# Two cross-attention layers with feed-forward: packed inputs, preparation inside the attention programs, and blank matmuls in the first fill

### Which function is being tuned?

```python
x = x + L0_xattn(layernorm(x), ctx, ctx)   # q = LN(x; g, b) @ Wq + bq; k, v from LN(ctx)
    # out = softmax(q k^T * 8**-0.5) v; LN(sigmoid(qn @ Wg) * (out @ Wo + bo)) * ln_o_g + ln_o_b
x = x + L0_ffn(layernorm(x))
    # silu(x w1^T * s1) * (x w2^T * s2) -> gelu(h h1^T * s) -> gelu(h h2^T * s) -> h w3^T * s3
x = x + L1_xattn(layernorm(x), ctx, ctx)   # q @ w_q.T + b_q, ..., softmax, out @ w_o.T + b_o
x = x + L1_ffn(layernorm(x))               # relu(x @ W1 + b1) @ W2 + b2
```

### What was edited?

- The host hands over packed inputs: x and the context by partition, all small vectors as one array of columns and one of rows, and the weight matrices already transposed and put side by side. The output is stored by partition.
- `prepare` is gone. Its work is done in the first attention's programs, ahead of their steps: `open_scalar` issues the loads of the columns, the attention weights and the feed-forward weights, `open_gpsimd` writes the constants, `open_tensor` and `open_vector` fold the biases. The zeroing of qk_sets goes from GpSimd to the end of `open_vector`.
- The feed-forward weights land raw in the part of x's tile that holds tiles 12 to 63. They are split at the end of steps -1, 0 and 1 on ScalarE (high part) and VectorE (rest), in 3, 5 and 5 groups of 128 x 512. The x tiles of that place are loaded after the splits, at steps 0 and 2.
- x is loaded in four parts (tiles 0 to 3, 4 to 11, 12 to 23, 24 to 63) in place of two, the first ahead of the context on the same queue.
- In steps -3 to 1 of the first attention TensorE issues four matmuls of a zeroed 128 x 512 16-bit tile at four places of each step, into the unused PSUM bank of `ps_av`.
- Many calls of `wait` become `wait_ge` with the same count.

```diff
+SPLIT_STEPS = {-1: range(0, FF_FIRST), 0: range(FF_FIRST, 8), 1: range(8, FF_GROUPS)}   # 3, 13
...
+def open_scalar(nc, t, a, op, act):
+    act.dma_start(t.cols[:, :], a["cols"]).then_inc(op.l0_loaded, 16)
+    act.dma_start(t.wa[:, 0, :, :].rearrange("p n d -> p (n d)"), a["l0_weights"]).then_inc(op.l0_loaded, 16)
...
+    load_x(t, act, 1)
+    raw = t.x[:, FF_RAW_TILE * P:FF_RAW_TILE * P + FF_GROUPS * 512]
+    for n, (first, last) in enumerate(((0, FF_FIRST), (FF_FIRST, FF_GROUPS))):
+        act.dma_start(raw[:, first * 512:last * 512], a["ff_weights"][:, first * 512:last * 512]).then_inc(op.ff_loaded[n], 16)
+    act.wait_ge(op.ident_ready, 1)
+    act.wait_ge(op.chain, op.SCALED)
...
+def split_weights_hi(nc, t, op, act, j):
+    for g in SPLIT_STEPS.get(j, ()):
+        act.wait_ge(op.ff_loaded[0 if g < FF_FIRST else 1], 16)
+        nc.scalar.activation(t.w_hi[:, g, :], raw_weights(t, g), ACT.Copy).then_inc(op.hi_taken, 1)
+def split_weights_lo(nc, t, op, dve, j):
+    for g in SPLIT_STEPS.get(j, ()):
+        dve.wait_ge(op.hi_taken, g + 1)
+        nc.vector.tensor_tensor(t.w_lo[:, g, :], raw_weights(t, g), t.w_hi[:, g, :].bitcast(F32), ALU.subtract).then_inc(op.lo_taken, 1)
...
+def keep_streaming(nc, t, out, count):
+    for _ in range(count):
+        nc.tensor.matmul(out, t.blank[:, 0:P], t.blank[:, :], start=True, stop=True)
...
+def open_vector(nc, t, op, dve):
+    nc.vector.memset(t.v_by_head[:, :, :, :], 0.0).then_inc(op.chain, 1)
...
+    dve.wait_ge(op.l0_loaded, 32)
...
+    dve.wait_ge(op.bias_done, 1)
...
+    nc.vector.memset(t.qk_sets[:, :, :, :, :], 0.0).then_inc(op.chain, 1)
...
 # TensorE, first attention
+                def lead(j, count):
+                    if gated and -3 <= j < 2:
+                        keep_streaming(nc, t, ps_av[:, :], count)
                 def step(j):
                     half_step(j - 2, 0, j, 1)
+                    lead(j, 4)
...
+                    lead(j, 4)
                     half_step(j - 2, 1, j + 1, 0)
+                    lead(j, 4)
...
+                    lead(j, 4)
                     i = j + 3
...
 # ScalarE, end of a step
+                    if gated:
+                        split_weights_hi(nc, t, op, act, j)
+                        if j == 0:
+                            act.wait_ge(op.lo_taken, FF_FIRST)
+                            load_x(t, act, 2)
+                        if j == 2:
+                            act.wait_ge(op.lo_taken, FF_GROUPS)
+                            load_x(t, act, 3)
...
 # VectorE, end of a step
+                    if gated:
+                        if j == 1:
+                            open_rows(nc, t, op, dve)
+                        split_weights_lo(nc, t, op, dve, j)
...
+                if gated:
+                    load_x(t, sp, 0)
                 for j in range(-8, N + 5):
                     step(j)
```

More of the change, by code:

```diff
@@ L109, in front_measure @@
     last.then_inc(front.stats_chain, 1)
-    wait(dve, front.stats_chain, 2 * i + 1)
+    dve.wait_ge(front.stats_chain, 2 * i + 1)
     wait(dve, front.norm_ready, i + 1 - front.slots)
@@ L121, in front_spread @@
 def front_spread(nc, t, front, dve, i, s):
-    wait(dve, front.stats_chain, 2 * i + 2)
+    dve.wait_ge(front.stats_chain, 2 * i + 2)
     wait(dve, front.rstd_ready, i + 1 - front.slots)
@@ L128, in front_power @@
 def front_power(nc, t, front, pool, i, s):
-    wait(pool, front.spread_ready, i + 1)
+    pool.wait_ge(front.spread_ready, i + 1)
     wait(pool, front.norm_ready, i + 1 - front.slots)
@@ L136, in front_normalise @@
 def front_normalise(nc, t, front, dve, i, s):
-    wait(dve, front.rstd_ready, i + 1)
+    dve.wait_ge(front.rstd_ready, i + 1)
     wait(dve, front.in_t_done, i + 1 - front.slots)
@@ L146, in front_turn_in @@
 def front_turn_in(nc, t, front, pe, i, s, bank):
-    wait(pe, front.norm_ready, i + 1)
+    pe.wait_ge(front.norm_ready, i + 1)
     wait(pe, front.x_lo_ready, i)
@@ L155, in front_take_in @@
 def front_take_in(nc, t, front, act, i, s, bank):
-    wait(act, front.in_t_done, i + 1)
+    act.wait_ge(front.in_t_done, i + 1)
     wait(act, front.up_done, 4 * (i + 1 - front.slots))
@@ L381, in attention, with __init__, sem @@
-def attention(nc, t, layer, front):
+COLS = {name: n for n, name in enumerate(("bq", "bk", "bv", "ln_q_g", "ln_q_b", "ln_kv_g", "ln_kv_b", "b_q", "b_k", "b_v", "Wg"))}
+FF_GROUPS, FF0_GROUPS = 13, 11
+FF_FIRST = 3
+FF_RAW_TILE = 12
+SPLIT_STEPS = {-1: range(0, FF_FIRST), 0: range(FF_FIRST, 8), 1: range(8, FF_GROUPS)}
+class Opening:
+    def __init__(self, nc, ctx, scratch, ps):
+        def sem(part):
+            return ctx.enter_context(nc.semaphore(f"open_{part}"))
+        self.wide = scratch[:, 0:3, :]
+        self.ps = ps
+        self.piece_row = ctx.enter_context(nc.sbuf_tensor("piece_row", [P, PER_TILE], F32))
+        self.sums = ctx.enter_context(nc.sbuf_tensor("open_sums", [P, 2], F32))
+        self.l0_loaded = sem("l0_loaded")
+        self.l1_loaded = sem("l1_loaded")
+        self.ff_loaded = [sem(f"ff_loaded{n}") for n in range(2)]
+        self.ident_ready = sem("ident_ready")
+        self.zeros_ready = sem("zeros_ready")
+        self.chain = sem("chain")
+        self.bias_done = sem("bias_done")
+        self.hi_taken = sem("hi_taken")
+        self.lo_taken = sem("lo_taken")
+    CLEARED, COUNTED, WIDENED, BIASED, SCALED, VALUE_WIDE, SETS_ZERO = 1, 2, 3, 4, 5, 6, 7
@@ new lines, in load_x @@
+def load_x(t, eng, n):
+    first, last = (t.load_steps + [t.tiles])[n:n + 2]
+    eng.dma_start(t.x[:, first * P:last * P], t.x_in[:, first * P:last * P]).then_inc(t.tiles_loaded[n], 16)
+def open_scalar(nc, t, a, op, act):
+    act.dma_start(t.cols[:, :], a["cols"]).then_inc(op.l0_loaded, 16)
+    act.dma_start(t.wa[:, 0, :, :].rearrange("p n d -> p (n d)"), a["l0_weights"]).then_inc(op.l0_loaded, 16)
+    act.dma_start(t.rows[:, :, :].rearrange("p n d -> p (n d)"),
+                  a["rows"].rearrange("(a n) -> a n", a=1).to_broadcast([P, 4 * P])).then_inc(op.l1_loaded, 16)
+    act.dma_start(t.wa[:, 1, :, :].rearrange("p n d -> p (n d)"), a["l1_weights"]).then_inc(op.l1_loaded, 16)
+    load_x(t, act, 1)
[4 more added lines that the diff above has]
+    act.wait_ge(op.chain, op.SCALED)
@@ new lines, in open_gpsimd @@
+def open_gpsimd(nc, t, op, pool):
+    nc.gpsimd.memset(t.ident[:, :], 0.0).then_inc(op.zeros_ready, 1)
+    nc.gpsimd.memset(t.minus_half[:, :], -0.5)
+    nc.gpsimd.memset(t.blank[:, :], 0.0)
+    nc.gpsimd.memset(t.one[:, :], 1.0)
+    pool.wait_ge(op.zeros_ready, 1)
+    nc.gpsimd.affine_select(out=t.ident[:, :], in_=t.ident[:, :], compare_op=ALU.not_equal, fill=1.0,
+                            base=0, pattern=[[-1, P]], channel_multiplier=1).then_inc(op.ident_ready, 1)
+    nc.gpsimd.memset(t.shift[:, :, :], 0.0).then_inc(op.zeros_ready, 1)
@@ new lines, in open_tensor @@
+def open_tensor(nc, t, op, pe):
+    c = COLS
+    pe.wait_ge(op.l0_loaded, 32)
+    pe.wait_ge(op.chain, op.WIDENED)
+    for n, (weight, col) in enumerate(((0, "ln_q_b"), (1, "ln_kv_b"), (2, "ln_kv_b"))):
+        nc.tensor.matmul(op.ps[:, n:n + 1], t.wa[:, 0, weight, :], t.cols[:, c[col]:c[col] + 1], start=True, stop=True)
+    nc.tensor.matmul(op.ps[:, 3:4], op.wide[:, 2, :], t.cols[:, c["Wg"]:c["Wg"] + 1], start=True, stop=True).then_inc(op.bias_done, 1)
+    pe.wait_ge(op.chain, op.SCALED)
+    pe.wait_ge(op.ident_ready, 1)
@@ new lines, in keep_streaming, with open_value_rows @@
+def keep_streaming(nc, t, out, count):
+    for _ in range(count):
+        nc.tensor.matmul(out, t.blank[:, 0:P], t.blank[:, :], start=True, stop=True)
+def open_value_rows(nc, t, op, pe):
+    pe.wait_ge(op.chain, op.VALUE_WIDE)
+    pe.wait_ge(op.l1_loaded, 32)
+    for n in range(2):
+        last = nc.tensor.matmul(op.ps[:, span(n, P)], op.wide[:, n, :], t.wa[:, n, 3, :], start=True, stop=True)
+    last.then_inc(op.bias_done, 1)
+def open_vector(nc, t, op, dve):
+    c = {name: t.cols[:, n:n + 1] for name, n in COLS.items()}
+    s = float(HEAD_DIM) ** -0.5
+    nc.vector.memset(t.v_by_head[:, :, :, :], 0.0).then_inc(op.chain, 1)
+    dve.wait_ge(op.chain, op.CLEARED)
+    for b in range(PER_TILE):
+        c0 = PER_TILE * HEAD_DIM + b
+        nc.vector.memset(t.v_by_head[b * SEQ:(b + 1) * SEQ, :, :, c0:c0 + 1], 1.0)
+    dve.wait_ge(op.ident_ready, 1)
+    row_of = t.ident[:, :].rearrange("p (g c e) -> p g c e", g=GROUPS, c=4)
+    for b in range(PER_TILE):
+        nc.vector.tensor_reduce(out=op.piece_row[:, b:b + 1], in_=row_of[:, :, 0:PARTS, b], op=ALU.add, axis=AX.XY)
+    for n in range(2):
+        last = nc.vector.tensor_reduce(out=t.later[:, n:n + 1], in_=row_of[:, :, n + 1:, :], op=ALU.add, axis=AX.XYZ)
+    last.then_inc(op.chain, 1)
+    dve.wait_ge(op.chain, op.COUNTED)
+    for b in range(PER_TILE):
+        nc.vector.tensor_scalar(t.halves[:, b, :], op.piece_row[:, b:b + 1].to_broadcast([P, SEQ]), -1.0, None, ALU.mult)
+    dve.wait_ge(op.l0_loaded, 32)
```

(138 more changed lines are left out.)

260 lines of the change are left out of this document (43 added, 217 removed).

### What does the profiler show before the change?

The page is one execution under the profiler, slowest core; times in us unless marked ns, Lnnn a source line. Parts: engine busy times, 40 slices in busy tenths (PEclk is TensorE's granted clock), DMA queues, the critical chain, the costliest instruction groups (busy, mean ns, idle before and its releaser), DMA issues. The chain is left out here.

```text
span 1058.5 us, 33021 instructions
## 1 busy us (share of the span) xinstructions
PE 954.6 (90%) x12347; PEld 737.1 (70%) x12347; DVE 705.1 (67%) x1899; ACT 776.6 (73%) x1472; POOL 392.8 (37%) x601
## 2 busy tenths in 40 slices
PE   3299999999975999999999999689999999979998
PEld 3167777777754788888888788446767666757886
DVE  7337888888774676667666765335666655559995
ACT  3138878887774888888888888427777777758886
POOL 6477999999950000000000000154444445011110
PEclk9559999999997999999999999859999999999999
DMA  8512212211100000000000000012222211100112
GB/s 217 145 53 59 65 59 60 63 52 52 38 5 2 1 1 0 0 0 0 0 0 0 0 0 1 20 55 60 62 64 61 64 61 58 38 3 21 40 40 60
DMA packets 62549, 41.88 MB, mean 40 GB/s; under 512 B 26000, under 2 KB 51344, under 8 KB 62416
## 3 DMA queue, kind: packets, MB, share of 16 engines
q1 hardware_dynamic: 60192, 39.61, 12.5%
q0 software_dynamic: 352, 0.27, 0.3%
q10 hardware_dynamic: 1872, 0.14, 0.1%
HBM read 16.93 MB, written 4.19 MB: 20 GB/s over the span
## 5 line engine op out<-in xcount | busy, mean ns | idle before, releaser
L769 DVE TENSOR_REDUCE top<-ps_w 128x16 f32<-128x1024 f32 x128 | 156.7, 1224 | 150.9 <-PE ps_w L526 150.5
L912 PE MATMUL g_ps<-g_h_lo,w_hi 128*128 128x512 f32 x512 | 205.7, 402 | 0.0
L913 PE MATMUL g_ps<-g_h_hi,w_hi 128*128 128x512 f32 x512 | 201.8, 394 | 0.0
L1128 DVE TENSOR_TENSOR g_h_lo<-g_h,g_h_hi 128x512 fp32r<-128x512 f32 x192 | 132.6, 691 | 90.9 <-ACT g_h_hi L1076 86.9
L132 POOL TENSOR_TENSOR front_rstd<-front_spread,minus_half 128x4 f32<-128x4 f32 x32 | 33.4, 1043 | 402.1 <-DVE front_spread L125 402.1
L631 ACT ACTIVATE prob_t<-ps_w 128x1024 f32<-128x1024 f32 x128 | 131.0, 1024 | 50.9 <-PE ps_w L529 50.8
L526 PE MATMUL ps_w<-qk_sets,qk_t 32*64 32x256 f32 x2048 | 152.9, 410 | 4.1 <-DMA qk_sets<-qk_t 4.1
L529 PE MATMUL ps_w<-qk_sets,qk_t 32*64 32x256 f32 x2048 | 134.8, 378 | 1.0 <-issue 1.0
L1076 ACT ACTIVATE g_h_hi<-g_h 128x512 fp32r<-128x512 f32 x192 | 121.4, 632 | 18.7 <-DVE g_h L1138 14.7
L721 POOL TENSOR_SCALAR normed<-x_res,moments,rstd 128x128 f32<-128x128 f32 x128 | 104.7, 824 | 74.0 <-PE ps_turn L616 73.0
L912 PEld LDWEIGHTS g_ps<-g_h_lo,w_hi 128*128 128x128 f32 x512 | 96.8, 189 | 22.2
(11 more groups left out here) (180 smaller groups left out, 2124.4 us busy)
## 6 DMA issues: line engine op xcount, KB each, us to landing
qk_sets<-qk_t SPq DMA_DIRECT2D x256, 64.0 KB, 1.9
ctx_in<-in_ctx SPq DMA_DIRECT2D x32, 128.0 KB, 2.5
ctx_in<-in_ctx_t SPq DMA_DIRECT2D x32, 128.0 KB, 2.7
out_x<-x_res SPq DMA_DIRECT2D x16, 256.0 KB, 2.3
raw_mid<-in_L_ffn_h_w SPq DMA_DIRECT2D x2, 1024.0 KB, 15.7
shift<-pieces SPq DMA_DIRECT2D x128, 16.0 KB, 2.6
x_res<-in_x SPq DMA_DIRECT2D x2, 512.0 KB, 8.4
raw_up<-in_L_ffn_w_w SPq DMA_DIRECT2D x2, 256.0 KB, 8.5
```

The source lines that it names most:

```text
L769: nc.vector.tensor_reduce(out=top[:, i % 2, half, :], in_=bank_pair(half).rearrange("p (a q) -> p a q", q=SEQ), op=ALU.max, axis=AX.X).the ...
L912: nc.tensor.matmul(out, w_hi, x_lo, start=first and w_lo is None, stop=False)
L913: return nc.tensor.matmul(out, w_hi, x_hi, start=False, stop=last)
L1128: nc.vector.tensor_tensor(h_lo[level][:, o, :], h[:, o % 2, :], h_hi[level][:, o, :].bitcast(F32), ALU.subtract).then_inc(lo_ready[level], 1)
```

### How fast was the old version?

| what | value |
|---|---|
| median of 3 runs (lowest to highest) | 1061.77 us (1061.74 to 1063.26) |
| the profiled execution: its own time, its span | 1060.35 us, 1058.5 us |
| busy share: PE, DVE, ACT, POOL | 90%, 67%, 73%, 37% |
| mean granted TensorE clock | 0.951 |
| HBM read, written | 16.93 MB, 4.19 MB |
| x load of 512 KB, issue to landing (median of two) | 8.4 us |

### What was predicted before the run?

Load waits and preparation were taken to bound the opening, GpSimd and half-clock TensorE the fill. From 1061.8 us: minus 20 start, plus 3 splits and load, minus 4 blanks, minus 0.5 store gives 1040 us, range 1029 to 1052.

### What happened to the run time?

New time over old: 0.9853, so faster.

The changed kernel takes 1046.9 us (median; 1042.14 to 1048.49) against 1061.76 us before: ratio 0.9853, 95% interval 0.9817 to 0.9889, or 14.9 us less. The profiled execution took 1048.49 us with a span of 1046.7 us, 11.8 us under the span before; it was the longest of the four executions of this kernel, while the profiled execution of the kernel before was 1.4 us under its median, so that the pair of profiles shows 3 us less than the medians do.

The account below looks back on a forecast made before the run.

Parts of the forecast that it names:

- The start: Opening of the first attention: without transposes, PSUM splits and load waits, first bn_stats near 19 us, minus 20 us.
- The two terms of the fill: Fill of the first attention: plus 3 us for weight splits and an x load, minus 4 us for the blank matmuls.
- Splits and an x load in the fill: Mostly steps 0 and 1: thirteen weight splits each on VectorE and ScalarE, and step 0's x load, add 3 us.
- The blanks: Fill: clock rises after one or two steps of blank matmuls; steps 0 and 1 halve their real work, minus 4 us.
- The packed store: End of the kernel: storing the output packed gives perhaps 0.5 us.
- The way to a slower kernel: Fill: clock stays 0.50 despite blanks, four steps each 7 us longer, about 24 us net, 1064 us; slower given 0.06.

Follow-up runs that it names:

- the second measurement: The unaltered changed kernel run again, five executions on one chip beside the kernel before and the change without blank matmuls: 1046.19 us, ratio 0.9868.

### Why the prediction held, and which terms were wrong

The prediction was 1040 us with a range of 1029 to 1052; measured were 1046.9 us. Direction and range held. The start was right. The two terms of the fill, which were to cancel to minus 1 us, came to about plus 10, and the range was wide enough to take that in.

The main cause of the measured gain is the earlier start. Preparation went into the first attention's programs, x and the context are loaded first, and the first bn_stats, the instruction with which the attention begins on VectorE, starts at 18.5 us instead of 39.4 us. Left without the blank matmuls, the kernel is still at 0.9887 of the kernel before (0.9869 to 0.9906), 12 to 13 us less. Which part of the earlier start is due to the packed inputs, the order of the loads or the missing transposes was not tried.

- The start, predicted near 19 us, minus 20: right, 18.53 us and minus 20.8. The two memsets took 3.5 and 6.9 us as forecast. The time between them was put at 6 us of small operations and took 6.6, with some luck: 3.5 us of it are a wait for TensorE's bias sums (1.83 us) and a pause at issue (1.66 us), which the sum didn't have, and the operations took about half of what was allowed for them.
- Splits and an x load in the fill, predicted plus 3: the step that failed. The thirteen splits of weights, some 9 us of VectorE's time, and the x load of step 0 were put at 3 us together without a working; for that load nothing waited. Not considered was what stands behind the splits in VectorE's order, a score reduction that TensorE needs: TensorE stopped for 3.76 us, and its clock then fell to 0.50. Nor was the last x load considered, 2560 KB at step 2, the largest loss that a run isolates: it lands in 11.4 us, and a small copy of the pipeline took as long beside it. Between the first and the 20th score reduction the lead over the kernel before shrank from 20.0 to 10.1 us, of which 3.9 us by the 8th; the prediction had it grow by 1. With the last load cut into four parts, the 10th reduction came 4.8 us earlier and the kernel took 0.9834 of before. With the splits two to a step and the load two steps later, the 8th came 3.3 us earlier and the kernel took 0.9822, 1040.68 us.
- The blanks, predicted minus 4: the clock came as forecast (it rose at 30 us, in the second step of blanks), its worth did not. Measured on one chip, the change took 1046.19 us with the blanks and 1046.99 us without them, with spreads of 4 us, so that a worth of 2 or 3 us can't be excluded; between the 2nd and the 6th score reduction, where the 4 us were expected, they brought 1.3 to 1.4 us in the profiles. Adding the blanks to the kernel before gave 1.0014 (0.9997 to 1.0031), though its clock rose at 52 instead of 81 us; there TensorE stayed busy for 10 of 10 us from 60 to 80 us, now with blanks in place of the lower rate. In the change steps 0 and 1 (from the 2nd to the 6th reduction) took 18.9 us, before 18.1 us, although the clock had doubled; with the same blanks and clock and the splits spread, they took 16.8 us. So what filled them now was the splits. The rate of TensorE was taken as the limit because it was busy for 10 of 10 us there in the kernel before, and the step was not looked at again with the splits in it.
- The packed store, predicted minus 0.5: not tried alone. From the last score reduction of the second attention to the end the lead goes from 11.4 to 11.8 us in one profile of the change and from 15.1 to 14.1 us in the other, so that nothing of this size can be told from them.
- The way to a slower kernel, the clock staying at 0.50 through the fill: it did not happen with the blanks. Blanks at half rate all through the fill, which this way priced, were in no run. Without blanks TensorE did run at half rate until about 60 us, and the 6th reduction came 1.1 to 1.7 us later for it.

By the profiled pair the sum is minus 20.8 for the start, plus 10.7 up to the 20th reduction, and minus 1 to 2 that drifts in and out later: the lead moves between 8.5 and 13.3 us through the rest of both attentions, in jumps of up to 1.7 us, with the two codes alike there. That gives the minus 11.8 of the profiles. The medians give minus 14.9, and minus 13.7 in the second measurement. The second profile of the change, with the same code, ends 14.1 us ahead, though it is only 0.7 us further ahead at the 20th reduction: so 2 to 3 us are the drift of single executions, whose cause is open.

### What carries over to other kernels?

A pipeline that starts 20 us earlier keeps that lead only if its fill has room: work moved into the fill is to be priced by what waits behind it in each engine's order, not by its own length, and put down in small pieces. A background load of megabytes should be cut and spread where the pipeline itself lives on small DMA copies. Raising TensorE's clock with blank matmuls can pay only where TensorE's real work sets the step, and only by what the blanks leave of it: in the kernel before it did, and the fill got 2.0 us shorter.

### What did the runs show of the hardware?

- A stop of 3.76 us on TensorE, at a clock of 1.00, was followed by matmuls at half rate from about 64 to 71 us (granted clock 0.70 in 60 to 70 us); with a stop of 1.86 us there the clock stayed at 1.00. The length of the stop alone doesn't decide: in two executions of the same kernel, the change without blanks, the clock stayed up after a stop of 2.97 us (granted clock 1.00 in 60 to 70 us, pairs of matmuls 0.70 us at 60 and at 70 us) and fell at about 64 us after one of 2.26 us (0.73 in 60 to 70 us, matmuls of 0.64 us in place of 0.38 us). The Trainium skill, TensorE: Matmul & The Clock Gate, section "HAM oscillation — how this bites in real kernels", describes waits that bring the clock down again and again; this trace agrees, with two such falls within 20 us, the second during the stop of 3.34 us.
- The x load is issued on ScalarE's queue and the small copies on SyncE's, and yet copies of 16 KB that land in a median of 2.4 us took up to 11.4 us beside it. The Trainium skill, DMA: Bandwidth & Descriptors, section "Issuing engines are not separate DMA queues", says that all issuers share the same 16 engines and interleave; the trace agrees, by the copies' 11.4 us and by 5.2 us with the load in parts.
- The granted clock of the profile can be wrong at the start. In the change without blanks the column says 1.00 from 20 to 60 us, while a pair of matmuls takes 1.22 us at 28 us and 0.70 us at 60 us. The mean clock of that profile (0.972) is too high by that; durations of one form decide.
- Of two equal operations of 128 x 64 on VectorE (they write `halves`), one took 0.18 us and the other 10.53 us before the change, by the record: it ended at 16.9 us, with the last of the memsets of GpSimd (16.8 us), which had issued transfers and then cleared qk_sets and `shift` in that time. After the change, with GpSimd done at 2.7 us, both took 0.29 us together. The reason was not tried.
